# Part-wise bias splitting, a reordered opening and other output banks in an eight-core attention block

**Profile.** The page is one execution under the profiler, slowest core; times in us unless marked ns, Lnnn a source line. Parts: engine busy times, 40 slices in busy tenths (PEclk is TensorE's granted clock), DMA queues, the critical chain, the costliest instruction groups (busy, mean ns, idle before and its releaser), DMA issues.

```text
span 92.1 us, 2712 instructions; the slowest of 8 cores (88.4 to 92.1 us)
## 1 busy us (share of the span) xinstructions
PE 78.5 (85%) x1111; PEld 60.4 (66%) x1114; DVE 52.2 (57%) x131; ACT 46.4 (50%) x120; POOL 29.5 (32%) x63
## 2 busy tenths in 40 slices
PE   4909977697989999999589999799699899989980
PEld 1106945586956868866456766576495878979960
DVE  0015798986578388388516347846930487555341
ACT  2703395908698674755531246547527753622200
POOL 7812807149500405409820431421220300070000
PEclk9997599999999999999855699999999999999999
DMA  0556888200000000000000000000000000000001
GB/s 32 94 96 211 153 222 310 100 7 0 4 7 0 4 7 0 0 7 0 0 0 7 4 0 0 7 0 0 7 0 0 7 0 0 4 24 7 28 22 35
DMA packets 2484, 3.24 MB, mean 35 GB/s; under 512 B 412, under 2 KB 1820, under 8 KB 2472
## 3 DMA queue, kind: packets, MB, share of 16 engines
q1 hardware_dynamic: 2184, 2.99, 11.4%
q10 hardware_dynamic: 288, 0.08, 1.2%
HBM read 2.80 MB, written 0.26 MB: 33 GB/s over the span
## 4 chain that ended last, share of the span: by engine, by line
PE 59%; ACT 13%; DVE 7%; issue 6%; DMA 6%; POOL 5%; SPq 0%; DVEq 0%; POOLq 0%
PE ps_a L317 9%; PE ps_o L347 8%; PE ps_g L397 6%; DMA we<-w_early 6%; ACT probs L688 6%; PE ps_g L266 4%; PE ps_b L323 4%; PE ps_a L299 3%; PE ps_b L411 3%; PE ps_g L317 3%; PE ps_g L255 2%; PE ps_g L261 2%; ACT ones_mask L744 2%; DVE mask_scale L941 2%; PE ps_g L383 2%
## 5 line engine op out<-in xcount | busy, mean ns | idle before, releaser
L688 ACT ACTIVATE probs<-ps_b 128x512 f32<-128x512 f32 x30 | 16.7, 595 | 12.9 <-PE ps_b L323 12.9
L853 DVE TENSOR_REDUCE top<-ps_a 128x4 f32<-128x512 f32 x21 | 13.9, 685 | 8.3 <-PE ps_a L317 4.1
L323 PE MATMUL ps_b<-by_head,keys 32*128 32x128 f32 x240 | 18.5, 285 | 0.0
L317 PE MATMUL ps_a<-keys,by_head 32*128 32x128 f32 x168 | 17.9, 282 | 0.0
L323 PEld LDWEIGHTS ps_b<-by_head,keys 32*128 32x128 f32 x240 | 17.0, 195 | 0.0
L317 PEld LDWEIGHTS ps_a<-keys,by_head 32*128 32x128 f32 x168 | 16.6, 193 | 0.2
L347 PE MATMUL ps_o<-probs,v_pad 128*32 128x128 f32 x256 | 11.2, 296 | 0.6 <-ACT probs L688 0.2
L317 PE MATMUL ps_g<-keys,by_head 32*128 32x128 f32 x72 | 10.9, 291 | 0.0
L538 POOL TENSOR_TENSOR rt<-ms,minus_half 128x1 f32<-128x1 f32 x8 | 4.4, 552 | 18.3 <-ACT ms L699 18.3
L317 PEld LDWEIGHTS ps_g<-keys,by_head 32*128 32x128 f32 x72 | 10.2, 202 | 0.1
L347 PEld LDWEIGHTS ps_o<-probs,v_pad 128*32 128x32 f32 x256 | 6.5, 115 | 3.0 <-ACT probs L688 1.5
(11 more groups left out here) (149 smaller groups left out, 156.2 us busy)
## 6 DMA issues: line engine op xcount, KB each, us to landing
wl<-w_late SPq DMA_DIRECT2D x1, 960.0 KB, 6.7
x_in<-x_tok SPq DMA_DIRECT2D x2, 128.0 KB, 2.2
we<-w_early SPq DMA_DIRECT2D x1, 256.0 KB, 4.9
s_in<-side_tok SPq DMA_DIRECT2D x1, 256.0 KB, 3.5
wm<-w_mid SPq DMA_DIRECT2D x1, 256.0 KB, 3.8
x_t<-x_feat SPq DMA_DIRECT2D x1, 256.0 KB, 5.1
out<-result SPq DMA_DIRECT2D x4, 64.0 KB, 1.5
we<-w_early SPq DMA_DIRECT2D x1, 128.0 KB, 5.7
```

What stands on the lines that cost most here:

```text
L317: mm = pe.matmul(bank_of_a(n, j)[:, of(h)], by_head[ph][rows, b, h, :], keys[ph][rows, of(b)], start=False, stop=h == HT - 1)
L323: mm = pe.matmul(bank_of_b(n, j)[:, of(h)], keys[ph][rows, of(b)], by_head[ph][rows, b, h, :], start=False, stop=h == HT - 1)
L688: act.activation(probs[:, n % 2, j * HT * S:(j + 1) * HT * S], bank_of_b(n, j)[:, :], ACT.Exp, scale=SCALE).then_inc(exp_done, 1)
L853: dve.tensor_reduce(top[:, n, HT * j:HT * (j + 1)], bank_of_a(n, j)[:, :].rearrange("p (h k) -> p h k", h=HT), AX.X, ALU.max, negate=True) ...
```

**Timings so far.**

| what | value |
|---|---|
| timed runs | 96.15 us and 93.89 us, median 95.02 us |
| profiled execution | 93.97 us |
| its span, first to last instruction of the slowest core | 92.1 us (core 0) |
| spans of the eight cores | 92.1, 88.4, 90.6, 88.7, 89.5, 91.4, 91.2, 89.5 us |
| busy on core 0 | PE 78.5 us (85%), DVE 52.2, ACT 46.4, POOL 29.5 |
| chain that ended last, by engine | PE 59%, ACT 13%, DVE 7%, issue 6%, DMA 6%, POOL 5% |

**Reference program.**

```
x = rmsnorm(tokens) * attn_norm_w                     # "x_n", "xm"
x = x * (1 + 0.1*tanh(cond @ film)) + cond @ film     # "film"
q, k, v = split(x @ qkv_w.T + qkv_b); q, k = rope(q), rope(k)
tokens += merge(attn(q, k, v, mask)) @ out_w.T + out_b              # units 0 to 3 (SELF)
cq = rmsnorm(tokens) @ wq; ck, cv = rmsnorm(side) @ wk, wv
update = merge(attn(cq, ck, cv, mask)) @ mha_out_w.T + b            # units 4 to 7 (CROSS)
gate = sigmoid(concat(tokens, update) @ gate_w.T + gate_b)
tokens += gate * update
g, val = split(rmsnorm(tokens) @ gu_w.T + gu_b)                     # "hidden units"
out = tokens + (silu(g) * val) @ down_w.T + down_b
```

**Patch.**

1. `split_gu` takes a part number. POOL runs one of four parts behind each of `mask_cross(0)` to `mask_cross(3)` in place of all of them behind `mask_cross(1)`.
2. The two large clearing writes (v_pad of the cross attention, gu_row) move from POOL to DVE's start.
3. In the opening, the three fillers between `film` and the first transpose are left out, the group ahead of `film` has eight in place of seven, and the one behind `rotated(1)` three as before. Fillers are added (two, one, one and one) behind the second transpose, behind `rotated(2)`, ahead of `turn_tops(0)` and behind `rotated(3)`; these write into ps_o, the bank of the `weigh` outputs. There are 19 fillers in place of 16.
4. `turn_tops(0)` goes ahead of `rotated(3)` on PE.
5. ACT spreads the mask of entry 0 alone ahead of the first heads, the other three behind them, and copies the second half of xm (`keep_xm(1)`) ahead of the side squares. The heads of entry 1 are made by POOL (`mask_self`), and the key sum of entry 0 moves from DVE to POOL. DVE normalises the second half of x ahead of `rope(1)`.
6. In the tail the products get other banks. The gate product no longer shares a bank with `out_mo`, and its wait for ACT's read of `out_mo` stands between its two matmuls. The banks of the scores are free for the tail one by one, as each last exponential is done, in place of all at once.

The diff, cut to its core:

```diff
-WARM_0, WARM_1, WARM_2, WARM_3 = 7, 3, 3, 3
+WARM_0, WARM_1, WARM_2, WARM_3, WARM_4 = 8, 3, 3, 2, 1
...
-                if k >= 3 and fills[k] == 0:
-                    pe.wait_ge(exp_done, NQ * UNITS)
+                if k >= A0 and fills[k] == 0:
+                    pe.wait_ge(exp_done, NQ * (UNITS - 1) + {B0: 1, B1: 2, A0: 3, A1: 4}[k])
...
-            def warm_up(n):
-
-                for k in range(n):
-                    pe.matmul(ps_b[k % 2][:, :], warm[:, 0:128], warm[:, :], start=True, stop=True)
+            def warm_up(n, to=ps_b[0]):
+
+                for _ in range(n):
+                    pe.matmul(to[:, :], warm[:, 0:128], warm[:, :], start=True, stop=True)
...
-                            pe.wait_ge(mask_set, NB)
...
+                            pe.wait_ge(mask_set, b + 1)
                             pe.wait_ge(summed[1], b + 1)
-                            pe.wait_ge(by_act, 2 + HT * b)
+                            pe.wait_ge(by_act, (2, 2, 2 + HT, 2 + 2 * HT)[b])
+                            wait(pe, masked_self, min(b, 1))
...
             film()
-            warm_up(WARM_1)
             pe.wait_ge(eye_s, 16)
             pe.wait_ge(x_normed, 1)
             turn(("xm", 0), x_n, 0, PB, PB)
-            warm_up(WARM_2)
+            warm_up(WARM_1)
             rotated(0, G2)
             rotated(1, G0)
-            warm_up(WARM_3)
+            warm_up(WARM_2)
...
                     if k == 1:
+                        pe.wait_ge(eye_set, 1)
+                        warm_up(WARM_4, ps_o)
+                    turn_tops(half)
+                    if k == 1:
                         rotated(3)
-                    turn_tops(half)
+                        warm_up(WARM_4, ps_o)
...
                     turn(("xm", 1), x_n, PB, PB, PB)
+                    warm_up(WARM_3, ps_o)
                     rotated(2)
+                    warm_up(WARM_4, ps_o)
...
             def gate_product(b, at):
                 to, done = take(("gate", b), 1, at)
                 pe.matmul(to[:, 0:S], wl[:, W_GATE, :], t1[:, of(b)], start=True, stop=False)
+                taken(pe, ("mo", b))
                 pe.matmul(to[:, 0:S], wl[:, W_GATE + 1, :], upd[:, of(b)], start=False, stop=True).then_inc(done, 1)
...
-            gate_product(0, G0)
+            gate_product(0, G1)
...
-            hidden_units(2, 0, G0)
-            hidden_units(2, 1, G1)
+            hidden_units(2, 0, B0)
+            hidden_units(2, 1, B1)
...
+            def mask_self(b):
+                pool.wait_ge(summed[0], b + 1)
+                pool.tensor_tensor(by_head[SELF][:, b, :, :], full_q[:, of(b)].unsqueeze(1).to_broadcast([D, HT, S]),
+                                   col[:, C_HEAD:C_HEAD + HT].unsqueeze(2).to_broadcast([D, HT, S]), ALU.mult
+                                   ).then_inc(masked_self, 1)
...
+            add_turned(0, (1,))
             add_turned(1)
+            mask_self(1)
             split_tops(0)
...
                     mask_cross(n - 2)
-                if n == 3:
-                    split_gu()
+                    split_gu(n - 2)
...
-            for b in range(NB):
-                act.activation(ones_mask[:, of(b)], mask_u8[:, of(b)], ACT.Identity, bias=col[:, C_REST:C_REST + 1],
-                               scale=mask_scale[:, b:b + 1]).then_inc(mask_set, 1)
+            spread_mask(0)
...
             heads(0)
+            for b in range(1, NB):
+                spread_mask(b)
+            keep_xm(1)
...
+            dve.memset(v_pad[CROSS][:, :, :], 0.0).then_inc(cross_cleared, 1)
+            dve.memset(gu_row[:, :], 0.0).then_inc(gu_cleared, 1)
...
             rope(0)
+            norm_x(1)
             rope(1)
-            norm_x(1)
```

More of the change, by code:

```diff
@@ L141, in build @@
         film_set, half_set, masked_q = sem("film_set"), sem("half_set"), sem("cross_heads_masked")
+        masked_self = sem("self_heads_masked")
         bias_set = sem("valid_mo_bias_set")
@@ L543, in root, with split_gu @@
                                    ).then_inc(root_set[n], 1)
-            def split_gu():
+            def split_gu(part):
                 mid, lo = (slice(i * QUADRANT, (i + 1) * QUADRANT) for i in (1, 2))
[L548 to L554, removed]
-                    pool.tensor_copy(gu_part[rows_of, 0:GU_ONES], gu_rest[rows_of, :]).then_inc(gu_step, 1)
-                pool.wait_ge(gu_step, 4)
-                pool.tensor_tensor(gu_part[lo, 0:GU_ONES], gu_rest[lo, :], gu_part[lo, 0:GU_ONES], ALU.subtract
-                                   ).then_inc(gu_step, 1)
-                pool.wait_ge(gu_step, 5)
+                if part == 0:
+                    pool.wait_ge(gu_s, 16 * PARTS)
+                    pool.tensor_copy(gu_part[:, :], gu_row[:, :]).then_inc(gu_step, 1)
+                elif part == 1:
+                    pool.wait_ge(gu_step, 1)
+                    pool.tensor_tensor(gu_rest[:, :], gu_row[:, 0:GU_ONES], gu_part[:, 0:GU_ONES], ALU.subtract
+                                       ).then_inc(gu_step, 1)
+                elif part == 2:
+                    pool.wait_ge(gu_step, 2)
+                    pool.wait_ge(masked_q, part + 1)
+                    for rows_of in (mid, lo):
+                        pool.tensor_copy(gu_part[rows_of, 0:GU_ONES], gu_rest[rows_of, :]).then_inc(gu_step, 1)
+                    pool.wait_ge(gu_step, 4)
+                else:
+                    pool.wait_ge(masked_q, part + 1)
+                    pool.tensor_tensor(gu_part[lo, 0:GU_ONES], gu_rest[lo, :], gu_part[lo, 0:GU_ONES], ALU.subtract
+                                       ).then_inc(gu_step, 1)
+                    pool.wait_ge(gu_step, 5)
             def biased_t2(b):
@@ L565, in biased_t2, with add_turned @@
                                    ALU.add).then_inc(t2_bias_set, 1)
-            def add_turned(b):
-                for r in (1, 0):
+            def add_turned(b, which=(1, 0)):
+                for r in which:
                     taken(pool, ("qk", b), 2 * (2 - r))
@@ L607, in _ @@
             pool.wait_ge(root_set[0], 1)
-            taken(pool, "film")
+            pool.wait_ge(pads_set, 1)
+            pool.wait_ge(cross_cleared, 1)
             for ph in range(2):
-                if ph == CROSS:
-                    pool.memset(v_pad[CROSS][:, :, :], 0.0).then_inc(pads_set, 1)
-                pool.wait_ge(pads_set, 3 * ph + 1)
                 heads = v_pad[ph][:, :, :].rearrange("t b (n c) -> t (b n) c", c=52)
@@ L615, in _ @@
                 pool.memset(heads[:, :, 35:36], 1.0).then_inc(pads_set, 1)
-                if ph == SELF:
-                    pool.memset(gu_row[:, :], 0.0).then_inc(gu_cleared, 1)
-                    pool.wait_ge(gu_cleared, 1)
-            pool.wait_ge(pads_set, 6)
+            pool.wait_ge(pads_set, 5)
             pool.wait_ge(mean_set[0], PAIRS)
@@ L666, in keep_v @@
                 src = full_in(act, key)
-                act.wait_ge(pads_set, 3 * (ph + 1))
+                act.wait_ge(pads_set, 3 + 2 * ph)
                 act.activation(
@@ L723, in hidden_tanh, with spread_mask @@
                 act.activation(hid[:, b, :], src[:, :], ACT.Tanh, scale=0.5).then_inc(taken_sem(("g", b)), 1)
+            def spread_mask(b):
+                act.activation(ones_mask[:, of(b)], mask_u8[:, of(b)], ACT.Identity, bias=col[:, C_REST:C_REST + 1],
+                               scale=mask_scale[:, b:b + 1]).then_inc(mask_set, 1)
             def mean_of_x(p):
@@ L754, in _ @@
             act.wait_ge(s_in_s, 16)
-            for b in range(2):
-                square(1, s_in, b)
-            keep_xm(1)
-            heads(1)
-            for b in range(2, NB):
+            for b in range(NB):
                 square(1, s_in, b)
@@ L841, in rope @@
                     return
-                for r in (0, 1):
-                    taken(dve, ("qk", b), 2 * (2 - r))
-                    dve.tensor_tensor(to_of[r][:, of(b)], to_of[r][:, of(b)], sined[r][:, of(b)], ALU.add
-                                      ).then_inc(summed[r], 1)
+                taken(dve, ("qk", b))
+                dve.tensor_tensor(full_q[:, of(b)], full_q[:, of(b)], sined[0][:, of(b)], ALU.add
+                                  ).then_inc(summed[0], 1)
                 dve.wait_ge(summed[0], b + 1)
```

51 lines of the change are left out of this document (25 added, 26 removed).

**Estimate beforehand.** Slowest core bounds the time: PE's stall, clock dips behind it, PE idles in opening and tail. 90.0 (core 5 without dip) - 1.32 - 0.94 - 0.87 = 86.9 us span, plus 1.87 around it: 88.7 us; range 87.4 to 91.2.

**Effect.** The edit saved 4.7% of the run time.

The changed kernel takes **88.94 us**, the median of eleven runs (88.54 to 91.71), against 93.81 us (92.36 to 96.15) for the kernel before on the same chip. The ratio is 0.953, 95% interval 0.948 to 0.958, so the change makes it 4.2 to 5.2% faster. The prediction was 88.7 us. The profiled execution took 88.54 us; its slowest core spans 86.8 us. In 9 of the 39 runs of kernels with the opening of before whose cores are on record (4 of 25 of before itself, three of five of e1, one of five of e3, one of four of e7), and in none of the 54 with the new opening, a single core held a mean clock near 0.925 and ended 3 to 6 us behind the others; the ratios leave these runs out, as they do the changed kernel's run of 91.71 us, and no trace shows where in the run that clock was lost.

A forecast was written before the change was run, and what follows sets the result against it.

The forecast's parts named there:

- The dips: Clock drops behind the stall at turn_tops(4) go with it; slowest core 92.1 to 90.0 us, 2.1 us gained.
- the sum: Addition of the forecast's terms, starting from core 5 without its dip at 90.0 us and reaching a span of 86.9.
- The first rival: A clock dip stays in at least one core behind other idles: 90.1 to 91.3 us, chance 0.18.
- The stall: PE's idle ahead of turn_tops(4), waiting for POOL's split of the maxima, goes entirely once split_gu is in parts: 1.32 us.
- The opening up to burst 0: Without fillers ahead of them, first transposes wait only for the identity, near 8.0 us; burst 0 comes 0.72 us earlier.
- the sign: Burst 0 starting earlier against the film product; no earlier start would show the forecast wrong.
- The opening behind burst 0: PE idles ahead of bursts 1 and 2 go, less added fillers at 0.27 us each: 0.07 and 0.15 us gained.
- The tail: New banks let products run inside PE's idles at the end: 0.87 us, between 0 and 1.1.
- The gate products: Tail, entries 0 and 1: the first matmul runs inside the idle for ACT's update, gaining 0.32 us each.
- The bias matmul: Tail, hidden units of entry 2: moves into the 0.23 us idle ahead of it, saving its 0.2 us.
- The rule: Opening: DVE and POOL sums exclude each other, costing DVE 0.45 us; not taken, as POOL should be done first.

The follow-up runs named there:

- e1: Kernel before with only the bias split in four parts, one behind each mask_cross: 90.48 and 90.94 us, ratio 0.969; three other runs 93.82 to 94.83.
- e3: Changed kernel with the opening of the kernel before put back: 90.18 us (93.86 in one run), ratio 0.961.
- e7: Kernel before with five fillers on PE ahead of turn_tops(4), the stall kept: 91.69, 92.09 and 92.61 us, 95.17 in one run; ratio 0.985.
- e2: Changed kernel with the bias split put back in one piece behind mask_cross(1): 91.38 us, ratio 0.977.
- e4: Changed kernel with the tail of the kernel before (banks and gate product) put back: 89.06 us, ratio 0.955.
- e9: The changed kernel again, unedited, as base for later variants on a third chip: 88.68 us, ratio 0.947.
- e5: Changed kernel without the five added fillers and with seven ahead of film in place of eight: 88.38 us, ratio 0.942.
- e10: Changed kernel with twelve fillers ahead of film and none of the five added: 88.14 us, ratio 0.930 from two of its five runs.
- e12: e10 with the mask's transfer moved from ACT's queue to SP's, behind the identity's: 86.78 us, ratio 0.926.

**Why the prediction came out close, step by step.**

From core 5 of before, without its dip, to core 1 of after the trace gives 90.0 to 86.8 us, and the steps can be put beside it. The mechanisms held; two terms were mis-sized, and part of the agreement is luck.

- **The dips** (2.1 us): the mechanism is right, the size is known only roughly. e7 takes only them away and gains 1.5 us by its ratio (0.2 to 2.7); e1 gains 2.9, of which 1.7 lie beyond the net stall below, and e2 loses 2.2, of which 1.0. The slowest span of e7, 89.9 us, belongs to a core whose burst 0 starts at 14.96 us as in core 5 of before, for which the sum had 90.0. The first rival, a dip that stays, did not come in the traced execution.
- **The stall** (1.32): 1.39 in the first stretch (before to e1), but 0.16 comes back behind it (43.23 to 43.39 on average over the cores without a dip), which the step had left out. What is late next is ACT: with the transposes early, the second half of `weigh` waits for the second exponential, which ends at 43.90 + 1.08 = 44.98 us, and starts at 45.04. Net 1.2.

```profile
43.90 1.08 ACT L701 ACTIVATE probs<-ps_b 128x512 f32<-128x512 f32 x2 [0.46 <-PE ps_b L325]
...
45.04 0.64 PE L349 MATMUL ps_o<-probs,v_pad 128*32 128x128 f32 x16
```

- **The opening up to burst 0** (0.72): 14.96 to 14.21 us in those two cores, 0.75, but as a match this is luck. The rows are core 5 of before, then core 1 of after, whose film product stands at 5.88 us in the opening above:

```profile
6.66 1.01 PE L239 MATMUL ps_g<-col,we 128*128 128x4 f32 x4 [2.17 <-DMA we<-w_early]
...
14.96 0.29 PE L317 MATMUL ps_a<-keys,by_head 32*128 32x128 f32 x2
```

```profile
14.21 0.27 PE L319 MATMUL ps_a<-keys,by_head 32*128 32x128 f32 x2
```

The film weights landed 0.78 us earlier for core 1. Against the film product, which the prediction named as the sign, burst 0 comes after 8.30 us in the one and 8.33 in the other, no earlier, and burst 2 after 15.13 and 14.60, 0.53 us earlier in place of some 0.9. The mechanism held all the same: the transposes wait for the identity. Over 32 cores of four profiled executions each (before, e1, e3, e7; after, e2, e4, e9) they follow the film product after 1.92 us before and 1.44 after on average, and burst 0 follows it after 8.01 and 7.59. The latest burst 0 of the eight moved from 15.14 to 14.16 us, the mean of the four executions, though the latest film product hardly did (6.99 and 6.90). What the step left out is that the sixteen rotated products behind the transposes now spend longer at the lower level (2.62 us before and 3.17 after on average).
- **The opening behind burst 0** (0.22): **mis-sized**, it was 0.56 (e3 against after). The step subtracted two idles and added three fillers at 0.27 us, a third of a group's 0.81. e5 shows what these three cost: burst 1 follows burst 0 after 3.36 us without its filler and 3.58 with it, burst 2 follows burst 1 after 2.60 and 2.92. That is 0.54 for three, 0.18 each; a product's duration runs on past the start of the next (the filler at 17.24 us in core 1 of after lasts 0.38 us, and burst 1 starts 0.32 behind its start). The Trainium skill, page "TensorE: Matmul & The Clock Gate", section "Back-to-back issue gap", gives about 216 ns for the gap of an isolated 512-column product and about 131 ns in a sustained stream of weight loads and products. By these figures, as an estimate, the three cost 0.65 or 0.39 us. The measured 0.54 lies between, with 0.22 for the filler ahead of burst 1 and 0.16 each for the two ahead of burst 2, and the measurement decides.
- **The tail** (0.87): **mis-sized**, it was 0.67 (e4 against after, mean of the cores). The gate products gave 0.22 and 0.15 in place of 0.32 each. The second matmul does start where the first one did, but the burst follows it after 0.42 us (55.00 to 55.42) in place of 0.32 (57.66 to 57.98). PE's weight loads, after and then before, show the difference:

```profile
55.00 0.30 PEld L386 LDWEIGHTS ps_g<-upd,wl 128*128 128x128 f32 x2 [0.66 <-ACT upd L722]
```

```profile
57.55 0.30 PEld L384 LDWEIGHTS ps_g<-upd,wl 128*128 128x128 f32 x2
```

Behind a wait the weights load with the matmul; in a row they load 0.11 us ahead of it (57.55 against 57.66). The bias matmul gave 0.23 and lost 0.10 again (the products behind it took 0.99 us to the next bias in place of 0.89), and 0.17 came from the products between, above all entry 3's gate product, where the step had nothing.
- **The rule** on DVE and POOL: POOL's key sum ran from 12.10 to 12.56 us and DVE's query sum of 0.29 us started at 12.51 (core 0 of after). The step's reason, that POOL is done when DVE starts, held but for 0.05 us there, so this core does not try the rule. Where POOL's norm root came late, it did not hold. e4 and e5 leave these two sums as changed; core 0 of e4, POOL and then DVE:

```profile
10.28 0.46 POOL L583 TENSOR_TENSOR keys<-keys,sined_k 128x128 f32<-128x128 f32 x1
10.40 0.47 DVE L857 TENSOR_TENSOR full_q<-full_q,sined_q 128x128 f32<-128x128 f32 x1
```

DVE's sum takes 0.47 us in place of 0.29 and ends 0.13 behind POOL's; in core 6 of e5 it takes 0.41 and ends 0.14 behind. So the two do get in each other's way, as the prediction's rule has it, but that costs up to 0.18 us in these traces, not 0.45.

The steps add to 3.13 us and the trace to 3.2. The whole came out closer than its parts: the opening was 0.3 too small, the stall and the tail 0.3 too large together, and 0.78 of the trace's 3.2 is the earlier film of the core that ended last.

**What to carry to other kernels.**

A stall of the busiest engine can cost twice, once as idle and once, in some cores, as a lower clock behind it: look at the windows behind the stall before pricing the piece of work that causes it, and fill the idle if it cannot be removed. Where eight cores scatter at their start, compare a stretch between two fixed instructions; it resolved 0.1 us here, where the time resolved one. Price a product in a row by the distance between starts, and one behind a wait with its weight load.

**What the runs showed that I had not expected.**

- PE's idle of 1.26 us behind `film` was followed by the 1.2 GHz level (core 7 of e10), and two fillers in its place were not; sixteen rotated products take 2.0 us at one level and up to 3.8 at the other. An idle of that length does not always cost the level: it was lost in four of eight cores behind the 1.32 us of e2 and kept behind 1.72 us in core 3 of e12, and what decides it stays open. Twelve, two and three fillers early are worth more here than five later on.
- A 64 KB mask that the changed kernel first reads between 6.6 and 8.5 us held the identity up by 1.3 to 2.9 us (e10 against e12, core by core), though another engine had issued it.
